# Router logits inside the norms, ranks counted on TensorE, the shared expert written out, one norm in front of the latents in place of two

## What was changed

The logits of both routers are computed inside the norm, four tiles after each group is transposed and copied, into a PSUM tile that outlives the block; the block that awaited the router's weights is gone. Norm 2 is gone, and the latents' own norm takes the constants of two norms in a row. In the routing, the expert sizes are summed by 32 accumulated matmuls with ones, and the rank of each token by accumulated matmuls over shifted slices of the one-hot tiles (1 + 15 for the first half of the tiles, 1 + 31 for the second), in place of a scan on DVE; the scaling of the rows by the score is on ACT (32 instructions) and the token numbers on POOL. The shared expert is Python-unrolled with two buffers for its hidden rows and outputs, the down matmuls of a chunk are issued behind the up matmuls of the next, and the list of experts by tile is computed on DVE at the end of that block.

```diff
-def layer_norm(nc, tag, src, dst, tiles, transposed=None, ident=None, loads=()):
+def layer_norm(nc, tag, src, dst, tiles, transposed, ident, logits, weights, loads=(), weights_loaded=None):
...
                         act.activation(transposed[:, g * 4 * P:(g + 1) * 4 * P],
                                        pt[g % 2][:].rearrange("p t q -> p (t q)"), ACT.Copy).then_inc(moved, 1)
             act.wait_ge(normed_act, tiles // 4 * 3)
-            if transposed is not None:
-                act.wait_ge(moved, tiles // 4)
-
-        if transposed is not None:
-            @block.tensor
-            def _(pe):
-                for g in range(tiles // 4):
+            act.wait_ge(moved, tiles // 4)
+
+        @block.tensor
+        def _(pe):
+            for g in range(tiles // 4 + 1):
+                if g < tiles // 4:
                     pe.wait_ge(normed, g + 1)
                     pe.wait_ge(normed_act, 3 * (g + 1))
                     if g >= 2:
@@ -215,6 +216,13 @@
                     for t in range(4):
                         mm = pe.transpose(pt[g % 2][:, t, :], dst[:, 4 * g + t, :], ident[:])
                     mm.then_inc(turned, 1)
+                if g and logits is not None:
+                    pe.wait_ge(moved, g)
+                    if g == 1 and weights_loaded is not None:
+                        pe.wait_ge(weights_loaded[0], 16 * weights_loaded[1])
+                    for t in range(4 * g - 4, 4 * g):
+                        mm = pe.matmul(logits[:, t, :], transposed[:, t * P:(t + 1) * P], weights[:], start=True, stop=True)
+                    mm.then_inc(projected, 1)
...
-def l0_router(nc, x_sb, xlnT, ident, rw, rb, b2, weight):
+def l0_router(nc, x_sb, ps_l, ident, rb, b2, weight):
...
         @block.tensor
         def _(pe):
-            for t in range(NT):
-                mm = pe.matmul(ps_l[:, t, :], xlnT[:, t * P:(t + 1) * P], rw[:], start=True, stop=True)
-            mm.then_inc(s_logit, 1)
             pe.wait_ge(s_weight, 1)
...
             s = Steps(dve, s_steps)
-            dve.wait_ge(s_logit, 1)
             s.mark(dve.tensor_tensor(logits[:], ps_l[:], rb[:].unsqueeze(1).broadcast_to([P, NT, E0]), ALU.add))
...
-                    dve.tensor_scalar(var[:, h, :], mv[:, h, :, 1], EPS, None,
-                                      ALU.add).then_inc(sem[h]["var_ready"], 1)
+                    twice = (1.0 + EPS, EPS * EPS, ALU.mult, ALU.add) if latents else (EPS, None, ALU.add)
+                    dve.tensor_scalar(var[:, h, :], mv[:, h, :, 1], *twice).then_inc(sem[h]["var_ready"], 1)
...
-def l1_route(nc, sent, spare, xlnT, gate, position, expert_pairs, n_tiles):
+def l1_route(nc, sent, gate_logits, position, ends):
...
+            pool.tensor_copy(sent[:, :, 2 * E:].bitcast(I32), token[:].broadcast_to([P, NT, WIDE - 2 * E])).then_inc(
+                tokens_set, 1)
+            pool.wait_ge(tokens_set, 1)
 
         @block.tensor
         def _(pe):
+            pe.wait_ge(hot_ready, 1)
+            pe.wait_ge(consts, 5)
             for t in range(NT):
-                mm = pe.matmul(ps_l[:, t, :], xlnT[:, t * P:(t + 1) * P], gate[:], start=True, stop=True)
-            mm.then_inc(logits, 1)
-            pe.wait_ge(hot_ready, 1)
-            pe.wait_ge(consts, 6)
+                mm = pe.matmul(ps_n[:], ones[:], hot[:, t, :], start=(t == 0), stop=(t == NT - 1))
+            mm.then_inc(sized, 1)
+
             for i in range(2):
-                pe.matmul(ps_r[:, i * HALF:(i + 1) * HALF, :], below[:], hot[:, i * HALF:(i + 1) * HALF, :],
-                          start=True, stop=True)
-                mm = pe.matmul(ps_c[:, i * HALF:(i + 1) * HALF, :], ones[:], hot[:, i * HALF:(i + 1) * HALF, :],
-                               start=True, stop=True)
-            mm.then_inc(counted, 1)
+                pe.matmul(ps_r[i][:], below[:], hot[:, i * HALF:(i + 1) * HALF, :], start=True, stop=False)
+                last = (i + 1) * HALF - 1
+                for back in range(1, last + 1):
+                    lo = max(i * HALF, back)
+                    mm = pe.matmul(ps_r[i][:, lo - i * HALF:, :], ones[:], hot[:, lo - back:last + 1 - back, :],
+                                   start=False, stop=(back == last))
+            mm.then_inc(ranked, 1)
 
         @block.scalar
         def _(act):
             act.wait_ge(best_ready, 1)
             act.activation(score[:], best[:], ACT.Sigmoid).then_inc(scored, 1)
+            act.wait_ge(scored, 1)
+            for t in range(NT):
+                act.activation(sent[:, t, 0:E], sent[:, t, 0:E], ACT.Copy, scale=score[:, t:t + 1]).then_inc(rows_scaled, 1)
+            act.wait_ge(rows_scaled, NT)
...
             full = [P, NT, E1]
-            dve.wait_ge(logits, 1)
-            dve.tensor_reduce(best[:], ps_l[:], AX, ALU.max).then_inc(best_ready, 1)
+            dve.tensor_reduce(best[:], gate_logits[:], AX, ALU.max).then_inc(best_ready, 1)
+            dve.wait_ge(consts, 5)
+            s.mark(dve.tensor_copy(num_f[:], num[:]))
+            s.settle()
+            s.mark(dve.tensor_scalar(from_end[:], num_f[:], -float(E1), None, ALU.add))
+            s.mark(dve.tensor_scalar(end[0][:], num_f[:], float(P), None, ALU.mult))
             dve.wait_ge(best_ready, 1)
-            dve.wait_ge(consts, 6)
-            s.mark(dve.tensor_copy(num_f[:], num[:]))
-            s.mark(dve.tensor_copy(tile_num_f[:], tile_num[:]))
-
-            s.mark(dve.tensor_tensor(mark[:], ps_l[:], best[:].unsqueeze(2).broadcast_to(full), ALU.is_equal))
...
             s.settle()
             dve.tensor_tensor(hot[:], num_f[:].unsqueeze(1).broadcast_to(full),
                               choice[:].unsqueeze(2).broadcast_to(full), ALU.is_equal).then_inc(hot_ready, 1)
-            dve.wait_ge(scored, 1)
-            s.mark(dve.tensor_tensor(sent[:, :, 0:E], sent[:, :, 0:E], score[:].unsqueeze(2).broadcast_to([P, NT, E]),
-                                     ALU.mult))
-            s.mark(dve.tensor_copy(sent[:, :, 2 * E:].bitcast(I32), token[:].broadcast_to([P, NT, WIDE - 2 * E])))
-            dve.wait_ge(counted, 1)
-
-            s.mark(dve.tensor_copy(before[0][:], ps_c[:]))
-            s.settle()
-            step, cur = 1, 0
-            while step < NT:
-                s.mark(dve.tensor_copy(before[1 - cur][:, 0:step, :], before[cur][:, 0:step, :]))
-                s.mark(dve.tensor_tensor(before[1 - cur][:, step:, :], before[cur][:, step:, :],
-                                         before[cur][:, 0:NT - step, :], ALU.add))
-                s.settle()
-                cur, step = 1 - cur, step * 2
-            s.mark(dve.tensor_copy(size[:], before[cur][:, NT - 1, :]))
-            s.settle()
-
-            s.mark(dve.tensor_scalar(end[0][:], num_f[:], float(P), None, ALU.mult))
-            s.settle()
-            s.mark(dve.tensor_tensor(mark[:, 0:E1, :], size[:].unsqueeze(2).broadcast_to([P, E1, NT]),
+            dve.wait_ge(sized, 1)
+
+            s.mark(dve.tensor_tensor(mark[:, 0:E1, :], ps_n[:].unsqueeze(2).broadcast_to([P, E1, NT]),
                                      end[0][:].unsqueeze(1).broadcast_to([P, E1, NT]), ALU.is_gt))
             s.settle()
...
-            s.mark(dve.tensor_tensor(past, end[at][0:1, :].unsqueeze(1).broadcast_to([1, 2 * TP, E1]),
+            s.mark(dve.tensor_copy(ends[:], end[at][0:1, :]))
+            s.mark(dve.tensor_tensor(first_of[:], end[at][:], tiles_of[:], ALU.subtract))
+            s.settle()
+            s.mark(dve.tensor_scalar(first_of[:], first_of[:], float(P), None, ALU.mult))
+            s.settle()
+            dve.wait_ge(ranked, 1)
+            for i in range(2):
+                of = slice(i * HALF, (i + 1) * HALF)
+                s.mark(dve.tensor_tensor(places[:, of, :], ps_r[i][:],
+                                         first_of[:].unsqueeze(1).broadcast_to([P, HALF, E1]), ALU.add))
+            s.settle()
+            s.mark(dve.tensor_tensor(places[:], places[:], hot[:], ALU.mult))
+            s.settle()
+            s.mark(dve.tensor_reduce(slot[:], places[:], AX, ALU.add))
+            s.settle()
+            s.mark(dve.tensor_copy(position[:], slot[:]))
+            s.settle()
...
+def l1_shared(nc, x_sb, xlnT, wgu, wd, sent, position, sorted_x, cleared, n_cleared, spare, ends, expert_pairs, n_tiles):
...
+        tile_num_f = a.sb("s_tile_num_f", [1, 2 * TP])
...
+        @block.gpsimd
+        def _(pool):
+            pool.iota(tile_num[:], [[1, 2 * TP]], base=0, channel_multiplier=0).then_inc(numbered, 1)
+            pool.wait_ge(cleared, 16 * n_cleared)
+            for t in range(NT):
+                if t % CT == 0:
+                    pool.wait_ge(y_added, t // CT + 1)
+                pool.indirect_dma_start(sorted_x, bass.IndirectOffsetOnAxis(ap=position[:, t:t + 1], axis=0),
+                                        sent[:, t, :], None).then_inc(scattered, 16)
+            pool.wait_ge(scattered, 16 * NT)
+
+        @block.tensor
```

(165 more changed lines are left out.)

20 lines of the change are left out of this document (3 added, 17 removed).

## What the kernel has to compute

```python
def _layernorm(x, axis=-1, eps=1e-05):
    m = jnp.mean(x, axis=axis, keepdims=True)
    v = jnp.var(x, axis=axis, keepdims=True)
    return (x - m) / jnp.sqrt(v + eps)
...
# _L0_ffn_ref: 16 experts, all computed for all tokens, weighted by the router
    logits = hidden_states @ router_w + router_b
    topw, topi = jax.lax.top_k(jax.nn.softmax(logits, axis=-1), 4)
    topw = topw / jnp.sum(topw, axis=-1, keepdims=True)
...
# _L1_xattn_ref: normalizes the latents again
    xn = layernorm(x, ln_x_g, ln_x_b)
    ln = layernorm(latents, ln_l_g, ln_l_b)
    q = ln @ W_q
...
# _L1_ffn_ref: 32 experts, one for each token, and a shared one
    shared_out = _swiglu(x, shared_gate_w, shared_up_w, shared_down_w)
    logits = x @ gate_w
    topk_ids = jnp.argmax(logits, axis=-1)
    scores = jax.nn.sigmoid(jnp.max(logits, axis=-1))[:, None]
    tokens_per_expert = jnp.zeros((E,), jnp.int32).at[topk_ids].add(1)
    order = jnp.argsort(topk_ids)
    sorted_x = (x * scores)[order]
    (grouped matmuls of sorted_x by expert, swiglu, back in token order)
    return (shared_out + routed_out).reshape(b, s, h)
...
x = x + _L0_xattn_ref(ctx_1024, ctx_1024, _layernorm(x), mask_SxS2_ik0, ...)
x = x + _L0_ffn_ref(_layernorm(x), ...)
x = x + _L1_xattn_ref(ctx_1024, _layernorm(x), mask_BxS2_bk0, ...)
x = x + _L1_ffn_ref(_layernorm(x), ...)
```

## The kernel as it stood

| | before |
|---|---|
| time, median of 3 runs | 1979.79 us |
| time of the profiled execution | 1976.26 us |
| its span | 1974.6 us |
| mean granted TensorE clock | 0.912 of full |
| busy: PE, DVE, ACT, POOL | 1620.2, 1050.6, 875.0, 326.2 us |
| norm 1 starts, router's logit matmuls run | 792.3; 820.1 to 833.9 |
| norm 2 starts, latents' statistics start | 1377.9; 1398.7 |
| norm 3 starts, second router's logit matmuls run | 1730.6; 1752.1 to 1765.9 |
| routing on DVE | 1765.9 to 1800.6 |
| shared expert, TensorE | 1802.4 to 1855.9 |
| last scatter issued, first routed matmul | 1862.0; 1871.4 |
| granted clock 1730 to 1802, 1802 to 1858, 1872 to 1974 | 0.50, 0.96, 0.92 |

### One profiled run, no edit

The page is one execution under the profiler, slowest core; times in us unless marked ns, Lnnn a source line. Parts: engine busy times, 40 slices in busy tenths (PEclk is TensorE's granted clock), DMA queues, the critical chain, the costliest instruction groups (busy, mean ns, idle before and its releaser), DMA issues. The chain is left out here.

```text
span 1974.6 us, 36124 instructions
## 1 busy us (share of the span) xinstructions
PE 1620.2 (82%) x10831; PEld 1055.6 (53%) x10929; DVE 1050.6 (53%) x3441; ACT 875.0 (44%) x1300; POOL 326.2 (17%) x560
## 2 busy tenths in 40 slices
PE   3279999988999998479999999997356999944597
PEld 2134444444444444457777777775354888842364
DVE  5546666766767665344434444344554565545232
ACT  4145555555555555224444444443442444431232
POOL 2211111112111111110000100000340000011445
PEclk9689999999999999559999999999667999957899
DMA  2433334433344430401101011010001111070222
GB/s 83 101 60 53 54 55 60 59 53 47 55 60 61 57 47 1 102 17 50 48 38 48 32 48 48 38 48 17 0 0 44 44 42 49 19 256 22 99 76 68
DMA packets 91955, 106.55 MB, mean 54 GB/s; under 512 B 11912, under 2 KB 74554, under 8 KB 90742
## 3 DMA queue, kind: packets, MB, share of 16 engines
q1 hardware_dynamic: 80886, 86.35, 21.4%
q10 hardware_dynamic: 7808, 11.54, 1.6%
q0 software_dynamic: 3072, 6.44, 0.9%
HBM read 71.39 MB, written 33.95 MB: 53 GB/s over the span
## 5 line engine op out<-in xcount | busy, mean ns | idle before, releaser
L930 DVE CUSTOM_DVE_ANT_0 masked<-ps_s,mask_bf 128x512 bf16<-128x512 f32 x512 | 344.5, 689 | 151.6 <-PE ps_s L609 95.6
L1448 DVE SCALAR_TENSOR_TENSOR x_sb<-e_ps_y,weight,x_sb 128x128 f32 x512 | 144.2, 344 | 283.2 <-PE e_ps_y L1266 283.2
L1266 PEld LDWEIGHTS e_ps_y<-w,e_hid 128*128 128x128 f32 x2048 | 248.2, 192 | 57.7 <-issue 34.7
L1266 PE MATMUL e_ps_y<-w,e_hid 128*128 128x128 f32 x2048 | 249.3, 275 | 0.0
L1366 ACT ACTIVATE e_hid<-e_ps_h,b 128x512 f32<-128x512 f32 x256 | 173.9, 687 | 166.4 <-PE e_ps_h L1253 159.6
L609 PE MATMUL ps_s<-k_st,q_st 128*128 128x512 bf16 x416 | 159.8, 384 | 72.8 <-DVE m_win L930 40.0
L1253 PE MATMUL e_ps_h<-xlnT,w 128*128 x448 | 210.8, 593 | 0.0
L633 PE MATMUL ps_p<-q_st,k_st 128*128 128x256 bf16 x1048 | 200.5, 273 | 0.0
L822 ACT ACTIVATE probsT<-ps_p 128x1024 f32<-128x1024 f32 x130 | 133.2, 1024 | 90.7 <-PE ps_p L633 89.9
L822 ACT ACTIVATE xln<-ps_p 128x1024 f32<-128x1024 f32 x132 | 135.2, 1025 | 81.8 <-PE ps_p L633 81.0
L633 PEld LDWEIGHTS ps_p<-q_st,k_st 128*128 128x128 bf16 x1048 | 102.8, 98 | 84.8 <-issue 0.8
(11 more groups left out here) (334 smaller groups left out, 2590.7 us busy)
## 6 DMA issues: line engine op xcount, KB each, us to landing
k_st<-k_parts SPq DMA_DIRECT2D x128, 128.0 KB
sorted_x<-e_empty SPq DMA_DIRECT2D x16, 528.0 KB
xln<-sorted_x SPq DMA_DIRECT2D x24, 264.0 KB, 2.9
k_parts<-key_parts SPq DMA_DIRECT2D x16, 384.0 KB
q_st<-q_parts SPq DMA_DIRECT2D x32, 192.0 KB
ctx_sb<-in_ctx SPq DMA_DIRECT2D x17, 256.0 KB, 15.2
e_rows<-in_ctx SPq DMA_DIRECT2D x16, 256.0 KB, 3.0
v_scratch<-e_v_out ACTq DMA_DIRECT2D x16, 256.0 KB, 2.0
```

Of the source, the lines that this page charges most:

```text
L930: dve.tensor_tensor_reduce(masked[:, j % 2, :], ps_s[j % 2][:], mask_bf[:, j // 4, wi, :], 1.0, NO_MAX, ALU.add, ALU.max, m_win[:, c:c + 1 ...
L1266: mm = pe.matmul(ps_y[e % 2][:, t, :], hid[:, e % 2, half, t * P:(t + 1) * P], w2[:, e, half, :], start=(half == 0), stop=(half == 1))
L1448: dve.scalar_tensor_tensor(x_t, ps_y[e % 2][:, t, :], w_t, x_t, ALU.mult, ALU.add).then_inc(y_added, 1)
```

## On the chip

The kernel now needs 2.8% less time.

The changed kernel takes 1922.45 us (median of four runs, 1918.99 to 1926.14) against 1978.66 us (median of four, 1976.41 to 1980.92): a ratio of 0.9716, 95% interval 0.9694 to 0.9739, 56.2 us less. The profiled execution of the changed kernel, at 1926.14 us, is the slowest of its four; its span is 1924.5 us, 50.1 us shorter than the span before. That of before lies at the fast end of its runs.

The account below looks back on a forecast made before the run. The kernel was taken as a chain of stages closed by barriers, so nearly every microsecond cut from a stage counts. 9.6 + 3.4 + 20 + 11 + 9 = 53 us takes 1979.8 to 1927 us, range 1912 to 1942.

Parts of the forecast that it names:

- the five terms: Whole kernel: first router 9.6, second router 3.4, norm before the latents 20, routing 11, shared expert 9; sum 53 us.
- Router's logits in norm 1: First router: logits start inside the norm, TensorE needs 19.7 us from there, vector work near 824.3 against 833.9; about 9.6 us.
- in norm 3: Second router: same arithmetic as the first gives only 3.4 us, since nothing idles there but one barrier.
- The norm: In front of the latents: removing the norm saves 20 us in which TensorE did nothing.
- Routing: Routing: counts and ranks on TensorE, scaling on ScalarE; positions come about 11 us earlier, VectorE waiting for part of the ranks.
- the price of the 32 short matmuls: Routing, expert sizes: 32 short matmuls, about 4 us, stand where VectorE took 12.3 us from row scaling to first use.
- The rank chain: Routing: adding up ranks on TensorE costs 16,900 columns, 14 us at half clock, some 9 if the clock rises.
- Shared expert: Shared expert written out: one table load, overlapped down matmuls, less the expert list mostly hidden under the last scatters; 9 us.
- The chunk itself: Shared expert: TensorE's 5.35 us a chunk (3.45 up, 1.9 down) bounds it, against 6.43 in the loop.
- The table load in every chunk: Shared expert loop: ScalarE loads its table every chunk and waits 4.05 us, 6.43 us a chunk; written out, one load stays.
- TensorE's pace: Shared expert: TensorE's 5.35 us a chunk is the bound, as are the four scatters of 1.26 us each.
- The feared way to slower: Shared and routed experts: long matmul chains leave the clock at half, 131 us of matmuls double, near 2050 us; slower 0.02.

## Afterwards

### Why the prediction was right in its total, and where its terms were off

The prediction was 1927 us, 53 us less, in a range of 1912 to 1942; measured were 1922.45 us, 56.2 us less. The main cause is the one it named: the stages stand behind barriers, and four of them lost work or idle time that stood alone on the path. By the two traces the removed norm gave 17.8 us, the logits inside the two norms 15.9, the routing 14.0 and the shared stage 6.4, 54.1 us together. With the norm put back alone the entry of the latents' block moved by 16.8 us, with the logits taken out again the two stages grew by 16.4 us, with the counts back on VectorE the routing grew by 6.8 us, and with the shared expert back in its loop that stage grew by 9.3 us. That the total came so close is in part luck: more was gained than forecast by 1.5, 1.4 and 3.0 us in three of the five terms, less by 2.2 and 2.6 us in the other two, and these misses cancel to 1.1. Term by term:

- Router's logits in norm 1, forecast 9.6 us, measured 11.1; in norm 3, 3.4 against 4.8. The mechanism was right: TensorE's idle time in the norm takes them up. The size was a little off: logits and transposes were forecast to need 19.7 us from the first logit on and took 18.3. A group of transposes had been charged at about 1 us and eight logit matmuls at 1.73; in turn they took 0.88 and 1.57.
- The norm, forecast 20 us, measured 17.8 in the two traces. Mis-sized: it was read from the norm's start to the start of the latents' statistics, but the latents' block has an entry of its own. GpSimd starts in it 5.2 us after its start in the context block, where it started in the norm after 2.75 us, and that difference of 2.4 us is paid in any case. The term is known to about 1 us: with the norm put back it came to 16.8 us, and in the six traces without the norm the step into the latents' block took 5.1 to 5.8 us.
- Routing, forecast 11 us, measured 14.0. The step that failed is the price of the 32 short matmuls, about 4 us: they took 1.03 us, and the sizes were used 1.1 us after the one-hot tiles. Those 3 us are the miss, since VectorE waits for the ranks and the ranks follow the sizes on TensorE. The rank chain was forecast at 9 us if the clock rises on the way and took 8.5 (1748.5 to 1757.0); VectorE waited 4.16 us for it. That wait makes one part of the change worthless: with the scaling alone back on VectorE the stage took 20.8 us against 20.7. With the counts back on VectorE there is no such wait; that kernel's routing took 27.5 us, and what it still gains on the 34.7 before, 7.2 us, is the scaling, the token numbers and the expert list taken off VectorE there, less 2.0 us of waiting for the counts.
- Shared expert, forecast 9 us, measured 6.4. The chunk itself came out as forecast, 5.22 us where 5.35 was expected. Two steps failed. The table load in every chunk and ScalarE's wait of 4.05 us were put first as what the loop costs; but that wait is for the gate matmul and was 4.87 us with the loads gone, and written out with the old order of matmuls a chunk still took 6.33 us, so the loads were worth 0.10 of the 1.21 us, and the overlap of the down matmuls with the next chunk 1.11. And TensorE's pace was taken to reach the end of the stage, with the scatters no slower and the list nearly hidden: in fact the scatters set the end. The first goes out 12.0 us after the stage's first matmul instead of 10.4, because the first down matmuls now stand behind the second chunk's up matmuls (with the old order it went out after 9.7 us). The 32 then run for 41.7 us without a wait for data, one of them stretched by 1.3 us, so 9.6 us of scatters were left after VectorE's last rows, against 5.0. In the sum, the last rows came 10.3 us sooner and the block's entry took 0.8 us less; the scatters took 4.6 us of that back.
- Not forecast: the routed experts took 99.0 us against 103.2 in the two traces. No part of the change touches them, and the traces of the six kernels with one part changed back or altered have 96.8 to 100.3 us. Some 2 us of it are the first steps: TensorE reached its fourth pair of tiles 10.5 us after the first (10.5 to 11.0 in the six others), 12.7 before, at a granted clock of 0.81 against 0.61 in the first 13 us. Whether the change causes that, or single executions differ so, stays open; the kernel before was traced once.
- The feared way to slower was that the long rank matmuls leave TensorE's clock at half through the shared and the routed experts; put at near 2050 us, though 1927 and 131 us make 2058. It did not come: the granted clock was 0.96 in the shared stage (1762 to 1805) and 0.93 in the routed one (1826 to the end). Nor did the straight code cost time: TensorE was busy for 42.85 of the 43 us of the shared stage.

A load of ScalarE's table took 1.28 us in every trace. The Trainium skill, "ScalarE: Activation LUTs", section "What ACT_TABLE_LOAD costs", gives about 1283 ns for the load, which agrees, and adds a drain of about 1380 ns, which no row here shows: with the loop back ScalarE waited 4.06 us for the gate matmul, loaded for 1.28 us, and its first activation began 0.01 us later. The loads' whole effect on a chunk was 0.10 us: without them VectorE's first product began 0.3 us sooner after the up matmuls' start, and then VectorE waited 0.17 us for the second of them.

### What to carry to other kernels

In a program of stages with barriers, price a removed stage from the entry of the stage before it to the entry of the one behind it, and then subtract what remains of that step once the stage is gone; 2 to 3 of 20 us were lost here. Before work is moved off an engine, see whether that engine will wait at the same place for something else: the 4.4 us of scaling were free on VectorE, once it had the ranks to wait for. When a stage's main engine is made faster, look at the engine that drains it, and at when its first and its last items become ready: the pipelining that made TensorE's chunk 1.1 us shorter put the first scatter 2.3 us later and brought the last two groups of rows within 1.8 us of each other, where their scatters take 10.

### What the runs showed of the hardware that was not expected

TensorE's clock. In norm 1 TensorE was busy for 17.44 of 19 us with logits and transposes, and the granted clock stayed at 0.50, the 1.2 GHz level. In the routing it rose from 0.50 to 1.00, the 2.4 GHz level, at about 1751.4, some 4.1 us after TensorE's first count matmul, with the rank matmuls running. In the shared and routed stages it stood at 0.96 and 0.93. Busy time by stretch after, in the order PE, PEld, DVE, ACT, POOL, then granted clock, DMA share, GB/s:

```profile
812.00:831.00 19.00, 17.44 (x85) 17.33 (x85) 1.15 (x4) 7.63 (x17) 0.94 (x1) 0.50 0.52 103
...
1748.50:1751.50 3.00, 3.00 (x13) 1.71 (x13) 2.86 (x7) 2.93 (x11) 0.00 (x0) 0.52 0.02 5
1751.50:1757.00 5.50, 5.50 (x38) 2.95 (x35) 1.31 (x11) 0.00 (x0) 0.00 (x0) 1.00 0.00 0
...
1762.00:1805.00 43.00, 42.85 (x189) 26.74 (x190) 15.81 (x23) 10.84 (x17) 23.70 (x26) 0.96 0.20 73
1826.00:1924.50 98.50, 82.58 (x431) 54.51 (x430) 34.70 (x72) 28.67 (x48) 47.23 (x48) 0.93 0.30 80
```

GpSimd and VectorE. In the traces of the changed kernel and of those with the norm, the logits, the scan or the scaling put back, exactly one scatter of the shared stage behind the first took 2.2 us instead of 0.96; with the loop back, and with the down matmuls in the old order, it took 2.97 us. It is always the one that starts while this VectorE instruction runs, the first step of the list of experts by tile (after):

```profile
1806.42 2.28 DVE L2299 TENSOR_TENSOR xln<-ends,s_tile_num_f 1x2048 f32<-1x2048 f32 x1
...
1808.80 2.27 DVE L2303 TENSOR_REDUCE s_tile_expert<-xln 1x64 f32<-1x2048 f32 x1
```

The scatter at 1807.33 ends at 1809.54, 0.84 us after the instruction; in all seven traces that have the list there it is 0.84 us, whether the scatter starts 0.9 us into the instruction or 0.15, as with the down matmuls in the old order:

```profile
1807.43 2.28 DVE L2299 TENSOR_TENSOR xln<-ends,s_tile_num_f 1x2048 f32<-1x2048 f32 x1
...
1807.58 2.97 POOL L2247 DMA_INDIRECT sorted_x<-sent,position  x1 [1.57 <-DVE sent L2293]
```

Where a scatter was already running when the instruction began it took 0.96 us (in five of the seven), and so did those beside the reduction, which is as long but reads one operand. The kernel before, which had the list in the routing, shows no stretched scatter. So moving the list behind the shared expert took some 5 us of VectorE's work out of the routing and put 1.3 us on the chain of scatters. Whether the move pays is not shown. VectorE now waits 4.16 us for the ranks at a place where the list could run, and the list took 5.3 us (1806.2 to 1811.6), so by estimate it would add only about 1.2 us to the routing. The Trainium skill, "GPSIMD Engine Reference", section "1. Specifications", says that GpSimd's interfaces to on-chip memory are shared with VectorE, with contention where a VectorE instruction has two inputs there; the traces agree with it, as the stretched scatter stands beside an instruction with two inputs and none beside the reduction with one. No kernel here took the list away, so the 1.3 us are read from the traces and not tested.
